# Two attention layers on eight cores: the outputs of head pairs 0 to 2 turned by DMA transposes instead of TensorE

**Profiler page.** One profiled execution on the slowest core, in us unless ns is written; L12 is line 12 of the kernel. 1 busy time (PEld: TensorE's weight loads), 2 busy tenths in 40 slices (PEclk: granted clock), 3 DMA queues, 4 the chain that ended last, 5 costly groups with the idle time before them and its releaser, 6 DMA issues.

```text
span 485.1 us, 15030 instructions; the slowest of 8 cores (482.7 to 485.1 us)
## 1 busy us (share of the span) xinstructions
PE 462.6 (95%) x5387; PEld 288.9 (60%) x5387; DVE 320.3 (66%) x602; ACT 385.6 (79%) x722; POOL 330.1 (68%) x298
## 2 busy tenths in 40 slices
PE   6899999999999999899988899999999999999997
PEld 4454666567655666556464546765577566675564
DVE  3888684787569857815685776957674688573034
ACT  4967787899889988995749577988988889979830
POOL 7665678568966897993015565884688658979910
PEclk9999999999999999999999899999999999999999
DMA  7910140110000400200000100200100012000004
GB/s 211 290 24 12 32 134 2 23 24 2 3 14 13 131 4 2 66 3 3 1 1 3 38 7 23 68 3 12 35 3 2 2 24 68 2 5 2 1 24 151
DMA packets 10999, 17.78 MB, mean 37 GB/s; under 512 B 1456, under 2 KB 6064, under 8 KB 10928
## 3 DMA queue, kind: packets, MB, share of 16 engines
q1 hardware_dynamic: 10928, 16.83, 12.0%
HBM read 10.50 MB, written 2.10 MB: 26 GB/s over the span
## 4 chain that ended last, share of the span: by engine, by line
PE 76%; ACT 10%; issue 6%; DVE 4%; DMA 2%; SPq 1%; POOL 1%; ACTq 0%; DVEq 0%; POOLq 0%
PE g_bank L661 19%; PE s_bank L738 11%; PE s_bank L739 10%; PE m_bank L677 7%; PE o_bank L757 5%; PE o_bank L758 5%; PE o_bank L759 5%; PE g_bank L692 3%; ACT p_f L1045 3%; ACT p_hi L1046 3%; PE o_bank L677 3%; PE s_bank L692 2%; DMA x_f<-x 2%; PE m_bank L692 2%; DVE maxes L1171 1%
## 5 line engine op out<-in xcount | busy, mean ns | idle before, releaser
L570 POOL TENSOR_TENSOR p_lo<-p_f,p_hi 128x512 f16<-128x512 f32 x252 | 294.1, 1187 | 88.4 <-ACT p_hi L1046 87.2
L1045 ACT ACTIVATE p_f<-s_bank 128x512 f32<-128x512 f32 x256 | 154.4, 603 | 43.8 <-PE s_bank L739 39.6
L1046 ACT ACTIVATE p_hi<-s_bank 128x512 f16<-128x512 f32 x256 | 154.4, 603 | 0.0
L1171 DVE TENSOR_REDUCE maxes<-m_bank 128x1 f32<-128x512 f32 x182 | 121.5, 686 | 31.1 <-PE m_bank L677 29.8
L738 PE MATMUL s_bank<-q_a,k_a 128*128 128x512 f16 x256 | 97.0, 379 | 7.0 <-ACT p_hi L1046 3.4
L758 PE MATMUL o_bank<-v,p_hi 128*128 128x64 f16 x960 | 99.4, 193 | 0.3 <-issue 0.3
L757 PE MATMUL o_bank<-v,p_hi 128*128 128x65 f16 x960 | 99.4, 194 | 0.2 <-DVE o_pair L1192 0.2
L759 PE MATMUL o_bank<-v,p_lo 128*128 128x65 f16 x960 | 99.0, 193 | 0.0
L739 PE MATMUL s_bank<-q_b,k_b 128*128 128x512 f16 x256 | 96.8, 378 | 0.0
L757 PEld LDWEIGHTS o_bank<-v,p_hi 128*128 128x128 f16 x960 | 88.5, 97 | 8.4 <-issue 1.1
L758 PEld LDWEIGHTS o_bank<-v,p_hi 128*128 128x128 f16 x960 | 88.0, 99 | 7.8 <-issue 0.4
(11 more groups left out here) (245 smaller groups left out, 748.7 us busy)
## 6 DMA issues: line engine op xcount, KB each, us to landing
w_in<-w_qkv SPq DMA_DIRECT2D x5, 768.0 KB, 6.6
x_f<-x SPq DMA_DIRECT2D x8, 256.0 KB, 7.7
proj_in<-w_proj SPq DMA_DIRECT2D x4, 512.0 KB, 6.0
k_b<-k_a SPq DMA_DIRECT2D x16, 128.0 KB, 2.3
q_a<-q_a SPq DMA_DIRECT2D x14, 128.0 KB, 2.3
out<-y SPq DMA_DIRECT2D x7, 256.0 KB, 2.2
y<-w_qkv SPq DMA_DIRECT2D x2, 768.0 KB, 12.4
w_in<-w_qkv SPq DMA_DIRECT2D x4, 192.0 KB, 6.0
```

Of the source, the lines that this page charges most:

```text
L570: pool.tensor_tensor(p_lo[:, u % 2, mt, :], p_f32[:, T // 2 % RING, half_cols(T % 2)], p_hi[:, u % 2, mt, :], ALU.subtract).then_inc(p_res ...
L1045: act.activation(p_f32[:, j % RING, half_cols(T % 2)], s[:, :], ACT.Exp, scale=EXP_SCALE)
L1046: act.activation(p_hi[:, u % 2, T % MT, :], s[:, :], ACT.Exp, scale=EXP_SCALE).then_inc(p_made, 1)
L1171: dve.tensor_reduce(maxes[:, h, mh, nt:nt + 1], m[:, :], AX.X, ALU.max).then_inc(max_read, 1)
```

**Old kernel.**

- time, median of 3 runs: 511.04 us (487.66 to 541.25)
- the profiled execution: 486.63 us
- its span, slowest core: 485.1 us (all cores 482.7 to 485.1)
- TensorE busy: 462.6 us, 95%
- ScalarE busy: 385.6 us, 79%
- GpSimd busy: 330.1 us, 68%
- VectorE busy: 320.3 us, 66%
- chain that ended last: TensorE 76%, ScalarE 10%, issue 6%, VectorE 4%, DMA 2%

**Task.**

```
# layer 0
q, k, v = w_qkv @ x                                  # (3, heads, 64, N), no bias
attn    = softmax(q^T k * 64**-0.5, axis=-1)         # (heads, N, N)
out     = w_proj @ (attn applied to v)               # (512, N)
x1      = groupnorm(out, 8 groups) * gamma + beta + x
# layer 1
h       = groupnorm(x1, 8 groups) * norm_w + norm_b
q, k, v = qkv_w @ h + qkv_b
h       = attn applied to v                          # the same attention
result  = x1 + proj_w @ h + proj_b
```

**Patch.** For pairs 0 to 2 of each layer the outputs are no longer transposed by TensorE into PSUM and split from there. ScalarE rounds half of `o_pair` to float16 in slots 2 and 10 of the next pair (`o_rows`, part 0), VectorE subtracts to get the low part (part 1), and SyncE issues a DMA transpose of each, 128 x 512 float16, into `o_hi` and `o_lo`: those of the first half ahead of the copies of the queries, those of the second half after them and ahead of the placing of the next shift. In layer 1 VectorE first adds the bias of the values to the rows, since it now varies along the free dimension; the bias comes as a new input broadcast over the partitions. Pair 3 keeps its TensorE transposes. `proj_in` moves into the last quarter of `y` to make room.

```
-TURN_SLOTS = (None, (13, 16), (13, 15), (9, 11))
+ROUND_SLOTS = (2, 10)
...
-            if p:
-                items += [("turn", L, p - 1, half) for half in range(NH)]
...
-        proj_in = sb("proj_in", [P, CT // 2, C], F32)
+        o_rows = sb("o_rows", [P, 2, QT, P], F16)
+        v_bias = sb("v_bias", [P, PAIRS - 1, P], F32)
+        proj_in = y[:, CT - 1, :].rearrange("p (k n) -> p k n", k=CT // 2)
...
+            def turn_rows(L, p, half):
+                n = L * (PAIRS - 1) * NH + p * NH + half
+                for part, (rounded, target, done) in enumerate(((rows_high, o_hi, turned_high),
+                                                                (rows_low, o_lo, turned_low))):
+                    sp.wait_ge(rounded, n + 1)
+                    sp.dma_start_transpose(target[:, p, half_cols(half)].rearrange("c (t q) -> c t q", t=QT),
+                                           o_rows[:, part, :, :].rearrange("q t c -> q (t c)")).then_inc(done, 16)
...
             def attend(L):
                 for p in range(PAIRS):
+                    if p:
+                        turn_rows(L, p - 1, 0)
                     if p < PAIRS - 1:
                         sp.wait_ge(g_high, HIGHS[("qk", L, p + 1, 1)] + 1)
                         for h in range(2):
                             copy_q(L, p + 1, h)
+                    if p:
+                        turn_rows(L, p - 1, 1)
                     place_shift(L, p, 1)
...
# TensorE
-                        if p and t in TURN_SLOTS[p]:
-                            turn(L, p - 1, TURN_SLOTS[p].index(t))
...
-                                    pe.wait_ge(*free(("turn", L, PAIRS - 2, 1)))
+                                    pe.wait_ge(*free(("v", L, PAIRS - 1, 1)))
+                                    pe.wait_ge(turned_high, 16 * (L + 1) * (PAIRS - 1) * NH)
+                                    pe.wait_ge(turned_low, 16 * (L + 1) * (PAIRS - 1) * NH)
...
# ScalarE
+                        if p and t in ROUND_SLOTS:
+                            round_rows(L, p - 1, ROUND_SLOTS.index(t))
...
+            def round_rows(L, p, half):
+                n = L * (PAIRS - 1) * NH + p * NH + half
+                if L:
+                    act.wait_ge(o_biased, p * NH + half + 1)
+                else:
+                    act.wait_ge(o_read, L * UNITS + 4 * p + 3 + half)
+                if n:
+                    act.wait_ge(turned_high, 16 * n)
+                    act.wait_ge(rows_low, n)
+                act.activation(o_rows[:, 0, :, :], o_pair[:, half * QT:(half + 1) * QT, :], ACT.Copy)\
+                    .then_inc(rows_high, 1)
...
# VectorE
+            def bias_rows(p, half):
+                dve.wait_ge(params_ready, 2)
+                dve.wait_ge(o_read, UNITS + 4 * p + 3 + half)
+                rows = o_pair[:, half * QT:(half + 1) * QT, :]
+                dve.tensor_tensor(rows, rows, v_bias[:, p, :].unsqueeze(1).to_broadcast([P, QT, P]), ALU.add)\
+                    .then_inc(o_biased, 1)
+
+            def low_rows(L, p, half):
+                n = L * (PAIRS - 1) * NH + p * NH + half
+                dve.wait_ge(rows_high, n + 1)
+                if n:
+                    dve.wait_ge(turned_low, 16 * n)
+                dve.tensor_tensor(o_rows[:, 1, :, :], o_pair[:, half * QT:(half + 1) * QT, :], o_rows[:, 0, :, :],
+                                  ALU.subtract).then_inc(rows_low, 1)
...
                         if T % MT == 0 and T >= 2 * MT:
                             divide(L, T // MT - 2)
+                            if L and p and t in (0, MT):
+                                bias_rows(p - 1, t // MT)
```

More of the change, by code:

```diff
@@ L109, in build_program @@
     params_dram = nc.dram_tensor("channel_params", (P, 8 * CT), F32, kind="ExternalInput").ap()
+    v_bias_dram = nc.dram_tensor("v_bias_rows", (P, C - P), F32, kind="ExternalInput").ap()
     out = nc.dram_tensor("out", (C, N), F32, kind="ExternalOutput").ap()
@@ L187, in side_slots @@
                     evict[QK_FIRST[p] + n + 1].append(("qk", p + 1, n // 3))
-        if p:
-            for half, t in enumerate(TURN_SLOTS[p]):
-                evict[t + 1].append(("turn", p - 1, half))
         def deal(its, size, first, last):
@@ L354, in build_program @@
         out_ready, stored = sem("out_ready"), sem("stored")
+        v_bias_loaded, o_biased = sem("v_bias_loaded"), sem("o_biased")
+        rows_high, rows_low = sem("rows_high"), sem("rows_low")
+        turned_high, turned_low = sem("turned_high"), sem("turned_low")
         block = ctx.enter_context(nc.Block())
@@ L511, in _ @@
             sp.dma_start(params[:, :], params_dram).then_inc(params_loaded, 16)
+            sp.dma_start(v_bias[:, :, :].rearrange("p a c -> p (a c)"), v_bias_dram).then_inc(v_bias_loaded, 16)
             for p in range(1, PAIRS):
@@ L1116, in _ @@
                     normalise(k, 0)
-            act.wait_ge(params_ready, 1)
+            act.wait_ge(params_ready, 2)
             open_layer(1)
@@ L1185, in divide @@
                 dve.wait_ge(o_made, U + 1)
-                if u % 4 == 0 and U:
-                    dve.wait_ge(g_made, INDEX[("turn", L, p - 1, 1) if p else ("turn", L - 1, PAIRS - 1, 1)] + 1)
+                if u % 4 == 0 and L and not p:
+                    dve.wait_ge(g_made, INDEX[("turn", L - 1, PAIRS - 1, 1)] + 1)
                 o = sums_bank(u)[:, 0:QT * (HALF + 1)].rearrange("p (q d) -> p q d", d=HALF + 1)
@@ L1239, in attend @@
                             evict(of_layer(L, it))
+                        if p and t in ROUND_SLOTS:
+                            low_rows(L, p - 1, ROUND_SLOTS.index(t))
                         if L == 0 and p == X_SUM_PAIR and t in X_SUM_SLOTS:
@@ L1468, in _ @@
             dve.tensor_scalar(qkv_bias, qkv_bias, WEIGHT_SCALE, None, ALU.mult).then_inc(params_ready, 1)
+            dve.wait_ge(v_bias_loaded, 16)
+            dve.tensor_scalar(v_bias[:, :, :], v_bias[:, :, :], WEIGHT_SCALE, None, ALU.mult).then_inc(params_ready, 1)
             open_layer(0)
@@ L1511 @@
         "w_proj1": np.ascontiguousarray(np.asarray(L1_conv_proj_w).T),
+        "v_bias_rows": np.ascontiguousarray(np.broadcast_to(np.asarray(L1_conv_qkv_b)[2 * c:3 * c - P], (P, c - P))),
         "channel_params": np.ascontiguousarray(np.concatenate([tiled(a) for a in (
```

**Outcome.** New time over old: 1.0045, so close to no change.

The changed kernel took 489.47 us (median of 8 runs, 488.22 to 490.2), against 487.67 us for the kernel before on the same chips. The ratio is 1.0045, with a 95% interval of 1.0031 to 1.0059: slower by about 2.2 us. I had forecast 484 us. The time lies inside my range (479 to 502) and within 2% of the time before, but on the other side of it.

A forecast was written before the change was run, and what follows sets the result against it. TensorE was taken to bound the attention, with ScalarE close behind. At most 5.3 us from the transposes, less 2 to 3 us given back, left 2 to 3 us: from 486.6 to about 484 us, range 479 to 502.

The forecast's parts named there:

- The value of the transposes: 48 of 64 transposes leave TensorE; four advance the chain by 0.44 us, so twelve half pairs are worth 5.3 us at most.
- gave back 2 to 3 us of it for ScalarE: In the attention, ScalarE is at 90% before the change and its waits grow, taking 2 to 3 us of the gain.
- VectorE's rest stays about what it was: VectorE's remaining work for the twelve half pairs stays about the same size, apart from layer 1's bias additions.
- The six bias additions: Layer 1: some 4 us more on VectorE, spread over an engine with over 10 us of slack in each stretch.
- ScalarE's rounding: ScalarE's eviction of 0.69 us becomes a rounding of the same size out of SBUF.
- I priced them as plain copies: 24 DMA transposes at a 128 KB copy's 2.3 us; two per half finish within some 5 us of slot 11.
- the slow transpose of 5 us and more: Rival: shift and held products wait about 5 us in each of six pairs, about 510 us; slower by over 2% 0.25.
- pair 2 had nearly no time left for its shift: Pair 2's shift is issued at 157.34 us and its first reader starts at about 160 us.
- the cause that I named, the transposes ahead of it: The 24 DMA transposes, new on the path, stand in SyncE's order ahead of the second head's shift.
- The estimate of 5.2 us for four blocks: DMA transpose at the skill's 1309 ns per 128x128 block, if that were its rate; no run so far showed it.

**Why the prediction was wrong.**

**The main cause.** The change puts more work on VectorE than it takes from it, at places where the row maxima are due, and the work that it takes off TensorE was worth next to nothing. The changed kernel took 1.0045 times the time before (1.0031 to 1.0059), 2.2 us more, where I had forecast 2 to 3 us less. With VectorE's new work cut to 4 of 128 columns, which brings VectorE's busy time back to that of the kernel before (320.0 and 320.3 us), it took 1.0000 times the time before (0.9982 to 1.0017). With 36 of the 64 TensorE transposes simply left out of the kernel before, the ratio was 0.9993 (0.9980 to 1.0005), 0.3 us less.

**The value of the transposes, the step that failed first.** I reckoned the 48 transposes at 0.44 us per four, 5.3 us, and gave back 2 to 3 us of it for ScalarE. The unit was read rightly from the chain, but ScalarE took nearly all of it. With 36 of them left out, TensorE was busy 3.0 us less and waited 5.0 to 5.8 us for the exponentials on the six cores without another delay, against 3.2 to 4.0 us before; the exponentials around slot 14 of pair 1 in layer 0 started at the same times within 0.01 us. I had seen that ScalarE was busy for 90% of these stretches and that the chain runs over it in places. I spread its effect evenly, and for its size of 2 to 3 us I had no row. What ScalarE does in the slots where the transposes stood would have told: it worked there without a gap, and its exponentials released the next scores. The chain of the changed kernel (start us, us, what) shows the same in pair 1 of layer 0, where four transposes stood at 110.03 us before:

```profile
109.51 0.49 ACT p_f L1059
110.00 0.60 ACT p_hi L1060
110.60 0.14 issue
110.74 0.38 PE s_bank L752
```

**"VectorE's rest stays about what it was", the step whose miss made it slower.** I reckoned the twelve low halves like the evictions that they replace. The eviction from PSUM took 0.74 us each time. The subtraction between two tiles in SBUF took 0.67 to 1.65 us, 0.98 us in the mean, 2.9 us more for all twelve. The six bias additions, taken as some 4 us on an engine with slack, took 4.7 us. The low halves of the weights grew as well, from 31.8 us for all to 35.8 (31.9 with the new work cut to 4 columns), a term that I did not have. ScalarE's rounding, 0.63 us for an eviction of 0.69, I had right. VectorE was busy 330.8 us instead of 320.3. The two new instructions in the changed kernel, by tile (count, ns min/median/max, first and last start):

```profile
L1236 DVE TENSOR_TENSOR o_rows<-o_pair,o_rows x12: 673/716/1652, 85.7 to 439.6; 128x512 f16<-128x512 f32 x12
L1228 DVE TENSOR_TENSOR o_pair<-o_pair,v_bias x6: 692/814/834, 327.4 to 437.7; 128x512 f32<-128x512 f32 x6
```

I judged this by the slack of a stretch of 50 us. What counts is the queue ahead of a due result. In pair 2 of layer 0 the low half stood one slot ahead of the join of the row maxima. The join started 0.9 us later by the clock of the trace, and since TensorE had come there earlier, it stood 1.9 us instead of 0.3. The first half of this pair took 30.0 us against 28.8 before, and 28.5 with VectorE's new work cut. This one place gave back 1.5 of the 2.2 us.

The stall alone does not make the time, as what was won by moving it was mostly paid elsewhere. With the low half moved behind the join, and its transposes behind all loads, that half pair was back at 28.3 us, but the time stayed at 1.0048 (1.0034 to 1.0062). The later slot cost 0.5 us in the second half of pair 1 in each layer, and on three of the eight cores ScalarE waited 1.4 to 1.6 us for the projection's weights. Why these were late is open.

**The wait of ScalarE for the bias, which I had left out.** In layer 1 ScalarE waits for the biased rows before it rounds them, 2.2 us in four places. In the first half of pair 1 this cost 0.3 us: 29.1 us against 28.7 before, and 28.7 again with only the additions cut to 4 columns. The first half of pair 3 lost 0.7 us (22.2 against 21.6). The additions do not explain that, as it took 22.2 us with them cut too. With plain copies in place of the transposes it took 21.9 us; the rest was not taken apart.

**The DMA transposes, right in their price.** I priced them as plain copies, 2.3 us to landing, and kept the slow transpose of 5 us and more as the rival that would give about 510 us (by its own terms, 5 us in each of six pairs on 484, it is 514). They landed in 2.4 to 2.5 us, and with plain copies in their place the kernel took 1.0037 (1.0022 to 1.0052), hardly other than with transposes. They were not free: TensorE waited 1.0 us in all for the turned low parts, and not at all with copies, while the wait for the shift in pair 2 of layer 0 grew with the copies from 0.4 us to between 0.8 and 2.0 us, for a reason that is not shown. I also wrote that pair 2 had nearly no time left for its shift. That held, as TensorE waited 0.4 us for it in layer 0 and 0.3 us in layer 1. But the cause that I named, the transposes ahead of it, was not what held it up in layer 0: SyncE was free at 155.3 us, and the shift was issued at 158.27 us, after VectorE had joined the maxima.

**What to carry to other kernels.**

Before counting work taken off the busiest engine, look at what the next engine does in just those slots: if it runs there without a gap and releases the next step, the saving turns into a wait. To price such work, leave it out with nothing in its place; here one such run showed that 36 of the 48 transposes are worth 0.3 us, 1.0 us at most by the interval, where I had put 5.3 us on all 48 before giving some back. And when work moves to an engine that has slack in the mean, read its queue in order up to each due result, the row maxima here, not its share of a long stretch.

**What the runs showed of the hardware.**

**VectorE with two inputs in SBUF is slowed by GpSimd.** Over the 8 cores of the changed kernel, the 24 low halves of 128 x 512 during which GpSimd was (nearly) idle took 674 to 679 ns. The 64 during which it was busy for over half of their time took 673 to 1661 ns, 1130 ns in the mean. In the same trace the row maxima, which read one PSUM tile, took 667 to 694 ns whether GpSimd worked or not, and the subtraction cut to 16 columns in one experiment took 0.16 us where GpSimd was idle and up to 1.15 us where it worked. This fits the Trainium skill (SBUF — State Buffer, Who interferes with whom): a VectorE instruction with two SBUF inputs contends with a GpSimd instruction that reads SBUF, one with at most one SBUF input, outside VectorE's 2-port modes, doesn't. The eviction before the change read one tile from PSUM and one from SBUF; turning the outputs by DMA brought both into SBUF, and GpSimd here is busy 68% of the span with instructions that read SBUF.

**A DMA transpose between SBUF tiles.** 128 x 512 float16 landed in 2.4 to 2.5 us (median); a copy of 128 KB elsewhere in the kernel landed in 2.3 us, and a plain copy of the same tile, put in the transpose's place, in 2.0 us. SyncE's issue took 1.2 us against 0.5 to 0.6 us for a copy (SyncE's timeline of the changed kernel; the last line is two copies):

```profile
102.00 1.20 SPq L473 DMA_TRANSPOSE o_hi<-o_rows  x1
103.33 1.19 SPq L473 DMA_TRANSPOSE o_lo<-o_rows  x1
...
105.86 1.13 SPq L446 DMA_DIRECT2D k_b<-k_a  x2
```

The estimate of 5.2 us for four blocks that I drew from the Trainium skill (VectorE: DVE Perf Modes, The three transpose paths; 1309 ns for one block) doesn't hold for one instruction with four blocks: here the measurement decides.
